# The end of a cross-attention block: the last two groups in another order, and 38 small matmuls

**Trace summary.** How to read it: one execution, slowest core, us unless ns; L and a number is a source line. 1 busy time by engine, 2 the same in 40 slices (tenths; PEclk the granted TensorE clock), 3 DMA queues, 4 the chain that set the end, 5 groups by cost and what they waited for, 6 DMA issues and landing times.

```text
span 238.4 us, 8294 instructions
## 1 busy us (share of the span) xinstructions
PE 217.8 (91%) x3500; PEld 201.9 (85%) x3500; DVE 173.8 (73%) x376; ACT 125.5 (53%) x269; POOL 92.1 (39%) x101
## 2 busy tenths in 40 slices
PE   6968996797999999999999999999999995999795
PEld 6958975686999899989998998989998984898795
DVE  2578368876989498968897789778984787178571
ACT  3468267258525972588148834785279533531240
POOL 6245206449721671247214741285108313014100
PEclk9999799999999999999999999999999999599999
DMA  6949992840000870069005900491018301000101
GB/s 197 283 158 205 241 285 83 210 98 3 3 3 15 220 173 4 4 195 208 3 4 180 219 7 5 145 219 41 4 55 195 70 1 49 3 0 3 38 6 44
DMA packets 21979, 23.11 MB, mean 97 GB/s; under 512 B 1559, under 2 KB 20663, under 8 KB 21943
## 3 DMA queue, kind: packets, MB, share of 16 engines
q1 hardware_dynamic: 21008, 21.84, 35.9%
q10 hardware_dynamic: 934, 0.75, 1.1%
HBM read 7.62 MB, written 2.10 MB: 41 GB/s over the span
## 4 chain that ended last, share of the span: by engine, by line
PE 63%; DVE 12%; ACT 8%; issue 7%; DMA 6%; POOL 1%; SPq 1%; ACTq 0%; POOLq 0%; DVEq 0%
PE bank L1062 18%; PE bank L1064 14%; PE bank L1063 14%; PE bank L1139 7%; DMA ctx_in<-in_ctx_t 4%; PE scores L1092 3%; ACT probs L612 3%; DMA stack_kq<-n_t 3%; DVE z_lo L935 2%; ACT parts L586 2%; ACT z_hi L631 2%; DVE mx L825 2%; PE bank L1079 2%; DVE recip L870 1%; PE bank L1206 1%
## 5 line engine op out<-in xcount | busy, mean ns | idle before, releaser
L1062 PE MATMUL bank<-z_hi,fc_hi 128*128 128x256 f32 x128 | 38.9, 304 | 2.6 <-DVE z_lo L935 2.6
L870 DVE RECIPROCAL recip<-bank 128x256 f32<-128x256 f32 x16 | 28.1, 1753 | 17.6 <-PE bank L1139 17.6
L1062 PE MATMUL bank<-proj_hi,g_hi 128*128 128x256 f32 x128 | 37.9, 296 | 1.5 <-DVE g_lo L889 1.5
L1064 PE MATMUL bank<-z_lo,fc_hi 128*128 128x256 f32 x128 | 36.5, 285 | 0.0
L1063 PE MATMUL bank<-z_hi,fc_lo 128*128 128x256 f32 x128 | 36.5, 285 | 0.0
L1064 PE MATMUL bank<-proj_lo,g_hi 128*128 128x256 f32 x128 | 35.7, 279 | 0.0
L1063 PE MATMUL bank<-proj_hi,g_lo 128*128 128x256 f32 x128 | 35.7, 279 | 0.0
L555 POOL TENSOR_TENSOR rs<-ve,power 128x1 f32<-128x1 f32 x16 | 9.8, 614 | 53.2 <-DVE ve L850 53.2
L569 POOL TENSOR_TENSOR o_lo<-o,o_hi 128x256 fp32r<-128x256 f32 x16 | 17.2, 1075 | 33.4 <-ACT o_hi L619 33.3
L626 ACT ACTIVATE fc_raw<-bank,fc_bias 128x256 f32<-128x256 f32 x64 | 26.6, 469 | 6.5 <-PE bank L1064 6.4
L1062 PEld LDWEIGHTS bank<-z_hi,fc_hi 128*128 128x128 f32 x128 | 24.8, 194 | 4.8 <-DVE z_lo L935 3.4
(11 more groups left out here) (125 smaller groups left out, 581.0 us busy)
## 6 DMA issues: line engine op xcount, KB each, us to landing
stack_kq<-parts SPq DMA_DIRECT2D x48, 256.0 KB
x_in<-in_x SPq DMA_DIRECT2D x8, 256.0 KB, 3.4
ctx_in<-in_ctx_t SPq DMA_DIRECT2D x7, 256.0 KB, 3.5
out<-y SPq DMA_DIRECT2D x7, 256.0 KB, 2.2
fc_raw<-in_fc_w SPq DMA_DIRECT2D x1, 1024.0 KB, 9.4
proj_raw<-in_proj_w SPq DMA_DIRECT2D x1, 1024.0 KB, 10.4
ctx_in<-in_ctx_t ACTq DMA_DIRECT2D x1, 256.0 KB, 4.3
w_raw_q<-in_q_w SPq DMA_DIRECT2D x1, 256.0 KB, 4.8
```

The lines of the kernel that those rows point to most:

```text
L870: ve.reciprocal(recip[:], bank7[:, 1, :, :]).then_inc(recip_made, 1)
L1062: mm(out_ap, a_hi, b_hi, start=first, stop=False, skip_group_check=True)
L1064: return mm(out_ap, a_hi, b_lo, start=False, stop=last, skip_group_check=True)
```

**Timings so far.**

| | before |
|---|---|
| three runs | 242.78, 240.8, 239.9 us (median 240.8) |
| the profiled execution | 240.44 us, span 238.4 us |
| mean granted PE clock | 0.979 |
| PE busy | 217.8 us (91%), 3500 matmuls |
| DVE, ACT, POOL busy | 173.8, 125.5, 92.1 us |
| chain that ended last, by engine | PE 63%; DVE 12%; ACT 8%; issue 7%; DMA 6% |

**Computes.**

```python
x = layer_norm(hidden_states, ln1_w, ln1_b)
q = (x @ q_w + q_b).reshape(B, LQ, H, HD).transpose(0, 2, 1, 3)
k = (encoder_hidden_states @ k_w + k_b)...
v = (encoder_hidden_states @ v_w + v_b)...
scores = jnp.einsum('bhqd,bhkd->bhqk', q, k) * scale
attn = jax.nn.softmax(scores, axis=-1)            # the mask is all ones
out = jnp.einsum('bhqk,bhkd->bhqd', attn, v)
hidden = out @ cproj_w + cproj_b + residual
y = layer_norm(hidden, ln2_w, ln2_b)
y = jax.nn.gelu(y @ fc_w + fc_b, approximate=True)
y = y @ proj_w + proj_b                           # 256 -> 1024 -> 256
return hidden + y
```

**Patch.** Four edits, all behind the fifth full step.

1. PE: the last quarter of proj of group 5 leaves the last full step and stands in `last_attention`, behind `turn_z2(6)`. There `weigh(7, 0)` follows, ahead of `shift(7, 1)` and of `fc_chunk(6, 0)`, and `weigh(7, 1)` moves from behind `fc_chunk(6, 2)` to behind `fc_chunk(6, 1)`.
2. PE: 24 small matmuls are added ahead of `turn_maxima(7, 1)` and 14 behind `shift(7, 0)`, into a part of a PSUM bank that is unused then.
3. DVE: in the last full step `parts_of(5, 3)` and `output(5)` no longer stand ahead of `normal2(6, 0)` and `normal2(6, 1)`; `parts_of(5, 3)` follows them, and `output(5)` follows `rest_of_z2(6)`. In `last_attention`, `parts_of(6, 2)` moves from ahead of `hidden(7, 1)` to behind `variance2(7, 1)`.
4. POOL: `keep_hidden` of groups 6 and 7 first waits for both halves of z2 of its group.

```diff
--- before.py
+++ after.py
@@ -531,6 +531,7 @@
                 row_scale(b, 1)
 
             def last_attention(b, c):
+                pool.wait_ge(z2_made, c.count(2, 2))
                 keep_hidden(c, 0)
                 keep_hidden(c, 1)
                 rest_of_o(b, 0)
@@ -1012,27 +1014,32 @@
                 parts_of(c, 2)
                 hidden(b, 0)
                 variance2(b, 0)
-                parts_of(c, 3)
+                if ahead:
+                    parts_of(c, 3)
                 maxima(a, 1)
                 if ahead:
                     rest_of_z(Group(a.j, a.c + 1))
                 hidden(b, 1)
                 variance2(b, 1)
-                output(c)
+                if ahead:
+                    output(c)
+                else:
+                    normal2(b, 0)
+                    normal2(b, 1)
+                    parts_of(c, 3)
 
             def last_attention(b, c):
-                normal2(c, 0)
-                normal2(c, 1)
                 rest_of_z2(c)
+                output(Group(0, c.c - 1))
                 outputs(b, 0)
                 parts_of(c, 0)
                 outputs(b, 1)
                 parts_of(c, 1)
                 hidden(b, 0)
                 variance2(b, 0)
-                parts_of(c, 2)
                 hidden(b, 1)
                 variance2(b, 1)
+                parts_of(c, 2)
                 normal2(b, 0)
                 normal2(b, 1)
                 parts_of(c, 3)
@@ -1344,22 +1351,25 @@
                 mlp_chunks(c, (2,))
                 if ahead:
                     turn_z(Group(a.j, a.c + 1))
-                mlp_chunks(c, (3,)).then_inc(mlp_made, 1)
+                    mlp_chunks(c, (3,)).then_inc(mlp_made, 1)
 
             def last_attention(b, c):
 
+                keep_clock(bank7[:, 0, 0, :], 24)
                 turn_maxima(b, 1)
                 shift(b, 0)
+                keep_clock(bank7[:, 0, 0, :], 14)
                 turn_z2(c)
+                mlp_chunks(Group(0, c.c - 1), (3,)).then_inc(mlp_made, 1)
+                weigh(b, 0)
                 shift(b, 1)
                 pe.wait_ge(z2_split, c.count(1, 1))
                 fc_chunk(c, 0)
-                weigh(b, 0)
                 pe.wait_ge(y_made, c.count(1))
                 fc_chunk(c, 1)
+                weigh(b, 1)
                 pe.wait_ge(gelued, c.count(4, 1))
                 fc_chunk(c, 2)
-                weigh(b, 1)
                 pe.wait_ge(gelued, c.count(4, 2))
                 fc_chunk(c, 3)
                 project(b, 0, None)

```

**Forecast.** PE, busy 91%, was taken as the bound, with a 2.47 us pause and 6.8 us of low clock. Its steps put project(7, 1) 3.5 sooner, the total 3.65: 240.8 - 3.65 = 237.1, range 236.0 to 239.3.

**Outcome.** Change in run time: -1.5%.

The changed kernel took 236.8 us in the median of 4 runs (235.63 to 237.26), the kernel before 241.01 us beside it (239.9 to 242.78). The ratio is 0.9848, with a 95% interval of 0.9805 to 0.9892: 1.5% faster, which is 3.7 us, or 4.2 us by the medians. Ratios and intervals here are worked out from the fast runs alone, so they are not quotients of the medians. The prediction was 237.1 with a range of 236.0 to 239.3. The profiled execution took 237.0 us, span 235.2.

What follows compares the result with a forecast made beforehand.

Steps and rivals of the forecast that it cites:

- z2 and the small matmuls: Group 6: transposes at 198.97 instead of 201.16, 2.2 us sooner; the 38 matmuls lie under DVE's chain and cost nothing.
- The held pair of ports: DVE's g_lo of the moved quarter competes with POOL's hb, which is asked for first; g_lo ends at 200.65.
- The end of 200.0: Moved quarter: g_lo ends at 200.0 if POOL does not hold it; total then 236.5.
- the end of 201.3: Moved quarter: g_lo ends at 201.3 if it stands behind both hb; at both places the total is 238.5.
- the pause of 0.3: PE ahead of group 6's last proj quarter, transposes at 218.0, held g_lo ready at 218.85; 0.3 us.
- the check beside them: Sum of PE's losses in the stretch to project(7, 1): 6.8 before, 3.1 of it clock, minus 3.3 now, gives 3.5.
- the second o_lo: POOL's o_lo of the second half, ready at 212.2 and needed by project(7, 1) at 213.0.
- fall a second time in the tail: Rival 3: low clock again in group 7 after the new 1.3 us wait; both falls give 243.4; chance 0.05.
- a gelu come late: Rival 4: gelu of chunk 0 or second o_lo over 1 us late; 238.5 to 239.5; chance 0.07.
- POOL's margin ahead of project(7, 1): Time to spare for the second o_lo before project(7, 1) needs it; under 1 us.
- The rival in which the clock falls near 202 all the same: Rival 2: clock dips near 202 for as long as before; project(7, 1) 2.9 later, total 240.0; chance 0.12.
- the pause of 1.78 that cost no clock: PE pause near 43 us in the kernel before that left full clock; argument for the forecast, against rival 2.

Runs made afterwards that it cites:

- the fastest version: Changed kernel plus early third-quarter split, weigh(7, 0) ahead of the moved proj quarter, and POOL's hb behind the last g_lo; 234.76 us, again 235.49 us.
- the third quarter split early: Changed kernel with group 6's third-quarter split, parts_of(6, 2), back ahead of hidden(7, 1) on DVE; 236.41 us, ratio 0.9806.
- weigh first: Changed kernel with parts_of(6, 2) back ahead of hidden(7, 1), plus weigh(7, 0) ahead of the moved proj quarter; 235.94 us, ratio 0.9819.

**Why the prediction was right.**

By its own steps, the measured times less the 0.89:

| step | forecast | measured |
|---|---|---|
| second z2 ends, transposes of group 6 | 198.97 | 199.07 |
| g_lo of the moved quarter ends | 200.65 | 200.49 |
| PE starts the moved quarter | 200.7 | 200.54 |
| fc of group 6 | 204.0 | 203.80 |
| project(7, 1) | 213.0 | 213.04 |
| PE's pause ahead of the third quarter of group 6 | 1.3 | 1.05 idle, 1.2 counted as in the forecast |
| transposes of group 7 | 218.0 | 217.97 |
| fc of group 7 | 220.35 | 220.10 |
| from there to the end | 14.4 | 14.21 |

*The total.* 4.09 was measured and 3.65 forecast. Up to project(7, 1) the change brings 3.50, forecast 3.54. From there to fc of group 7 it took 7.06 us, forecast 7.35; and the last group ran 0.19 faster than before, by no doing of the change. So 0.29 of the gap is a pause that was forecast and did not come, and 0.19 is luck.

*z2 and the small matmuls.* Right, both to 0.1 us. That the 38 lie under DVE's chain and cost nothing is shown by the kernel without them; that there is no room for many more is shown by the doubled ones.

*The held pair of ports.* The value between the two ends was right for the reason given: hb first, then g_lo. The end of 200.0 needed a free g_lo, and the end of 201.3 both hb in a row; the engines alternate instead. But the hold was sized 0.3 us too long. From the end of the second z2 to the end of g_lo it took 1.48 us at both places (199.90 to 201.38, 217.93 to 219.41), where the sum had 1.75 and 1.80, as the first hb began under the cast and not behind it. At the first place z2 itself came 0.1 late, so little of this shows in the table. The rule of the Trainium skill that I weighed there held, in SBUF — State Buffer, Terms, as in GPSIMD Engine Reference, Specifications: g_lo, with its two SBUF inputs, is held by hb, and takes 0.69 as soon as hb is moved away. In the second place g_lo was held too, forecast to end at 218.85 and seen at 218.52; so the pause of 0.3 that I gave PE there did not come.

*The clock.* The mechanism was right and the price too high. The steps are worked out at full clock and do not use it; the check beside them puts 3.1 us on 6.8 us of low clock. The kernel with only the small matmuls added shows 2.53 up to project(7, 1) (23.62 against 26.15). Two things are in the difference. The first 1.2 us of the dip fell on waits that were there anyway: fc of group 6 starts 12.81 behind the scores with the small matmuls and 12.83 without. And behind it the engine lost less than half of its pace: a 128x256 matmul starts 0.214 us behind its neighbour at 1.2 GHz (203.59 to 205.73 before, ten matmuls) and 0.118 at 2.4 GHz.

*The order.* With 3.1 for the clock the forecast leaves 0.55 for it; 1.38 was measured, of which the place of weigh is 0.50. The two errors of the check cancel in part.

*o_lo.* I had the second o_lo made at 212.2, 0.8 ahead of its use; it was made at 212.89 (213.78 less 0.89) and is what project(7, 1) waited for. ACT's o_hi, from which it is made, waits in the program for project(7, 0), and in the trace starts 0.09 behind its end (212.46 and 212.55); the forecast left that wait out. That project(7, 1) came at 213.04 against 213.0 is luck to that extent, about 0.2 us.

*The rivals.* The clock did not fall a second time in the tail, nor did a gelu come late: ACT had 0.7 us to spare ahead of fc_chunk(6, 2). POOL's margin ahead of project(7, 1) was used up, for a loss of 0.2. The rival in which the clock falls near 202 all the same is what the kernel without the small matmuls does, by half: my argument against it, the pause of 1.78 that cost no clock, did not carry that far: with pauses of 0.79, 1.52 and 0.81 the clock fell there. I would give that rival more than 0.12 if the 38 were fewer.

*The basis.* The two profiled executions, 240.44 and 237.0, differ by only 3.4, since the changed one had the longer low clock at its start. The medians differ by 4.2 in the first set and by 3.6 when the changed kernel was timed again (240.59 and 236.95). The forecast of 3.65 lies among these, and none of these sets can tell 3.65 from 4.09.

**What to carry to other kernels.**

A pause of TensorE may cost its own length and again as much behind it at half the clock (here 2.47 us of pause, and 2.5 us for the dip). Matmuls that nobody reads are free there if the engine would wait anyway, and their number is bounded by the wait. They save the clock only; real work moved into a pause gains the pause as well, even where the clock holds: weigh ahead of the moved quarter gave 0.84 us. Look also at what runs at the same time on VectorE and POOL: a wait can go because two wide instructions no longer meet. When one wait is removed, look at once for the one that it hid (here g_lo, held by POOL), and move POOL's wide instructions away from VectorE's on the path, both from z2 and from the split behind it.

**What the runs showed that I had not expected.**

The low clock in the first 36 us differs between executions of the same program. In one trace of the fastest version it reaches from 18 to 35 us, 17 us in all, in the other it is 3.4 us, and in the first the work behind it comes 4.2 us later. I took it for a fixed part of the program. What sets it was not tried.

The last group runs at one of two paces. From fc of group 7 to the end it is 14.03 to 14.24 us in nine of the thirteen traces, and 14.38 to 14.44 in four: the kernel before, the changed one again (44.08 - 29.69 = 14.39), the third quarter split early, and weigh first. All are at full clock. Neighbouring matmuls start 0.113 us apart in the first trace of the changed kernel and 0.118 in the second. What chooses between the paces stays open. It moves 0.2 us, and so the 4.09 of the tail may be 3.9.
